# Graph attention block on eight cores: inverse roots by a ScalarE square root, pair scalings on ScalarE, separate banks at the end, and a new order

## What was changed

Each function of VectorE that waits for its own earlier step is cut into one function per step, and ScalarE's copy of the transposed attention into its two halves; the lists of all engines get a new order. The first inverse root of runs 3 and 4 and the second of runs 2, 3 and 4 become a square root on ScalarE (which adds epsilon as its bias) and a reciprocal on VectorE; the others stay a power on GpSimd. One small square root ahead of them brings the table. The last scaling of runs 0, 1 and 2 moves from VectorE to ScalarE, for which VectorE makes a column of minus mean times root. The hidden product of runs 3 and 4 gets a bank for each half, with a relu for each half, and the output of these runs another bank. `rows3` is loaded after the inputs `x` instead of before two of them.

```diff
+NORM_ON_ACT = (0, 1, 2)
+ROOT_1, ROOT_2 = (3, 4), (2, 3, 4)
+H1_BANKS, FFN_BANKS = ((7, 7), (7, 7), (6, 6), (1, 2), (4, 5)), (7, 7, 6, 3, 2)
...
 # ScalarE
+            def norm_act(j):
+                act.wait_ge(nm2_ready, NORM_ON_ACT.index(j) + 1)
+                r = run_tiles(j)
+                for t in range(r.start, r.stop):
+                    last = s_.activation(xr[:, t], xr[:, t], ACT.Identity, bias=nm2[:, t:t + 1], scale=rs2[:, t:t + 1])
+                last.then_inc(y_scaled, 1)
+            def warm_root():
+                act.wait_ge(s_const_v, 3)
+                s_.activation(root_spare, eps_sb, ACT.Sqrt)
+            def root_1(j):
+                act.wait_ge(ln1[j], 3)
+                s_.activation(ve1[:, r], mv1[:, r, 1], ACT.Sqrt, bias=eps_sb).then_inc(root1_done, 1)
+            def root_2(j):
+                act.wait_ge(ln2[j], 2)
+                s_.activation(ve2[:, r], mv2[:, r, 1], ACT.Sqrt, bias=eps_sb).then_inc(root2_done, 1)
             def relu(j):
+                if SUM_ON_PE[j]:
+                    for ft in range(FT):
+                        act.wait_ge(h1_done, h1_count(j, ft))
+                        s_.activation(h1[:, run_tiles(j), ft], h1_place(j, ft), ACT.Relu, bias=b1_sb[:, ft:ft + 1]).then_inc(h1_relu, 1)
...
 # ScalarE, end of its list
             ot_copy(3)
             o_exps(4)
             relu(3)
+            warm_root()
             ot_copy(4)
             relu(4)
+            root_1(3)
+            norm_act(1)
+            root_2(2)
+            root_1(4)
+            norm_act(2)
+            root_2(3)
+            root_2(4)
...
 # VectorE
+            def inverse_v2(j):
+                dve.wait_ge(root2_done, ROOT_2.index(j) + 1)
+                v_.reciprocal(rs2[:, r], ve2[:, r]).then_inc(inv2_v, 1)
+            def shift_2(j):
+                v_.scalar_tensor_tensor(nm2[:, r].unsqueeze(2), mv2[:, r, 0:1], -1.0, rs2[:, r].unsqueeze(2), ALU.mult, ALU.mult).then_inc(nm2_ready, 1)
...
 # VectorE, end of its list
             o_finish(4)
-            norm_2(1)
+            stats_1(3)
             gamma_1(2)
+            join_1(3)
             residual_1(2)
+            gamma_1(3)
             stats_2(2)
-            stats_1(3)
-            gamma_1(3)
+            inverse_v1(3)
             stats_1(4)
+            join_2(2)
+            join_1(4)
             residual_1(3)
+            inverse_v2(2)
             gamma_1(4)
+            shift_2(2)
+            inverse_v1(4)
             stats_2(3)
             residual_1(4)
+            join_2(3)
             stats_2(4)
-            norm_2(2)
+            join_2(4)
+            inverse_v2(3)
             norm_2(3)
+            inverse_v2(4)
             norm_2(4)
...
 # TensorE
             def ffn_add(j):
                 pe.wait_ge(ob_done, j + 1)
-                pe.wait_ge(h1_relu, j + 1)
-                mm(ps[:, RUN_BANKS[j], 0:O], ident, o_b2[:, RUNS[j][0]], start=True, stop=False)
+                if j == 3:
+                    pe.wait_ge(h_elu, HD * CHUNKS)
+                else:
+                    pe.wait_ge(h1_relu, h1_count(3, 1))
+                mm(ps[:, FFN_BANKS[j], 0:O], ident, o_b2[:, RUNS[j][0]], start=True, stop=False)
...
 # TensorE, end of its list
             ffn_in(3)
+            ffn_add(3)
+            ffn_out(3)
             out_transpose(4)
-            ffn_add(3)
+            ffn_add(4)
             ffn_in(4)
-            ffn_out(3)
-            ffn_add(4)
             ffn_out(4)
...
 # GpSimd, end of its list
             add_b2(4)
-            inverse_2(2)
-            inverse_1(3)
-            inverse_1(4)
-            inverse_2(3)
-            inverse_2(4)
```

More of the change, by code:

```diff
@@ L192, in run_tiles, with h1_count, h1_place @@
             return slice(RUNS[j][0], sum(RUNS[j]))
+        def h1_count(j, ft):
+            return sum(FT if SUM_ON_PE[i] else 1 for i in range(j)) + (ft + 1 if SUM_ON_PE[j] else 1)
+        def h1_place(j, ft):
+            n = RUNS[j][1] * P
+            return ps[:, H1_BANKS[j][ft], 0:n] if SUM_ON_PE[j] else ps[:, H1_BANKS[j][ft], ft * n:(ft + 1) * n]
         def run_before(j):
@@ L436, in pt_high @@
                     act.wait_ge(y_done, FT * T * (c - 2))
-                for odd in range(2):
-                    copy(att_part(u, 0, odd), att_psum(u, odd)).then_inc(pt_hi, 1)
+                copy(att_part(u, 0, odd), att_psum(u, odd)).then_inc(pt_hi, 1)
             def pt_copy():
@@ L528, in ot_copy @@
                 copy(oT[:, run_tiles(j)].rearrange("p t i n -> p (t i n)"), ps[:, RUN_BANKS[j], 0:RUNS[j][1] * O]).then_inc(ot_out, 1)
-            def relu(j):
[L531 to L535, removed]
+            def norm_act(j):
[9 more added lines that the diff above has]
+                act.wait_ge(ln1[j], 3)
+                r = run_tiles(j)
+                s_.activation(ve1[:, r], mv1[:, r, 1], ACT.Sqrt, bias=eps_sb).then_inc(root1_done, 1)
+            def root_2(j):
+                act.wait_ge(ln2[j], 2)
+                r = run_tiles(j)
+                s_.activation(ve2[:, r], mv2[:, r, 1], ACT.Sqrt, bias=eps_sb).then_inc(root2_done, 1)
+            def relu(j):
+                if not SUM_ON_PE[j]:
+                    act.wait_ge(h1_done, h1_count(j, 0))
+                    for ft in range(FT):
+                        last = s_.activation(h1[:, run_tiles(j), ft], h1_place(j, ft), ACT.Relu, bias=b1_sb[:, ft:ft + 1])
+                    last.then_inc(h1_relu, 1)
+                else:
+                    for ft in range(FT):
+                        act.wait_ge(h1_done, h1_count(j, ft))
+                        s_.activation(h1[:, run_tiles(j), ft], h1_place(j, ft), ACT.Relu, bias=b1_sb[:, ft:ft + 1]).then_inc(h1_relu, 1)
             act.dma_start(a_sb, a_rows).then_inc(s_arow, 16)
@@ L597, in _ @@
             pt2_copy(0)
-            h_exps(2, 0)
+            h_high(1, 3)
             exp_1(4)
             o_exps(0)
+            w_copy(1, 0)
+            h_exps(2, 0)
+            w_copy(1, 1)
+            h_ramp(2, 0)
+            ot_copy(0)
             h_exps(2, 1)
-            h_ramp(2, 0)
-            pt_high(4)
+            pt_high(4, 0)
+            h_high(2, 0)
             h_ramp(2, 1)
-            ot_copy(0)
-            w_copy(1, 0)
+            relu(0)
             h_exps(2, 2)
+            h_ramp(2, 2)
+            pt_high(4, 1)
+            h_high(2, 1)
+            h_high(2, 2)
             h_exps(2, 3)
[L609 to L613, removed]
+            scores_2(1)
             h_ramp(2, 3)
-            h_high(2, 2)
+            exp_2(1)
             y_high(3, 0)
+            pt2_copy(1)
+            y_high(3, 1)
+            o_exps(1)
             h_high(2, 3)
[L618 to L622, removed]
             h_exps(3, 0)
             h_ramp(3, 0)
-            o_exps(1)
             h_exps(3, 1)
+            h_ramp(3, 1)
             w_copy(2, 1)
-            h_ramp(3, 1)
+            ot_copy(1)
+            w_copy(2, 0)
+            h_exps(3, 2)
             h_high(3, 0)
-            h_exps(3, 2)
+            h_ramp(3, 2)
+            relu(1)
             h_high(3, 1)
-            ot_copy(1)
             scores_2(2)
-            h_ramp(3, 2)
             h_exps(3, 3)
             exp_2(2)
-            relu(1)
             h_ramp(3, 3)
@@ L773, in xt_low, with pt_low @@
                 v_.tensor_sub(xT0_lo, xT[:, 0], xT0_hi.bitcast(F32)).then_inc(xt0_lo_s, 1)
[L775 to L778, removed]
+            def pt_low(u, odd):
+                dve.wait_ge(pt_hi, 2 * (u - T) + odd + 1)
+                v_.tensor_sub(att_part(u, 1, odd), att_psum(u, odd), att_part(u, 0, odd).bitcast(F32)).then_inc(pt_lo, 1)
             def y_low(c, ft):
@@ L823, in ffn_sum, with inverse_v1, partial_statistics, join_statistics @@
             def ffn_sum(j):
-                return lambda t: ps[:, RUN_BANKS[j], 0:O] if SUM_ON_PE[j] else z_all[:, t]
-            def statistics(j, ln, before, src, st, mv, ve):
+                return lambda t: ps[:, FFN_BANKS[j], 0:O] if SUM_ON_PE[j] else z_all[:, t]
+            def inverse_v1(j):
                 r = run_tiles(j)
-                for t in range(r.start, r.stop):
+                dve.wait_ge(root1_done, ROOT_1.index(j) + 1)
+                v_.reciprocal(rs1[:, r], ve1[:, r]).then_inc(inv1_v, 1)
+            def inverse_v2(j):
+                r = run_tiles(j)
+                dve.wait_ge(root2_done, ROOT_2.index(j) + 1)
+                v_.reciprocal(rs2[:, r], ve2[:, r]).then_inc(inv2_v, 1)
+            def partial_statistics(j, ln, src, st):
+                for t in range(*run_tiles(j).indices(TILES)):
                     last = v_.bn_stats(st[:, t], src(t))
                 last.then_inc(ln, 1)
+            def join_statistics(j, ln, before, st, mv):
                 dve.wait_ge(ln, before + 1)
-                v_.memset(spare, 0.0)
-                for t in range(r.start, r.stop):
+                v_.memset(spare[:, 3 * j + before:3 * j + before + 1], 0.0)
```

(140 more changed lines are left out.)

294 lines of the change are left out of this document (158 added, 136 removed).

## The computation

```python
def gat_heads(x, adj, W, a):
    Wh = einsum('bnf,hfo->bhno', x, W)
    e = leaky(f1[..., None] + f2[..., None, :])       # f1, f2: Wh times the halves of a
    e = where(adj > 0, e, -1e9)
    return einsum('bhnm,bhmo->bhno', softmax(e), Wh)

h   = elu(gat_heads(x, adj, W_heads, a_heads))         # 4 heads of 256
out = elu(gat_heads(concat(h), adj, W_out, a_out))     # 1 head of 256
y   = relu(out @ w1 + b1) @ w2 + b2 + out
g   = (y - mean(y)) / sqrt(var(y) + 1e-5) * gamma + beta
x   = layernorm(x + g)                                 # (v - mean) / sqrt(var + 1e-5)
```

## The kernel as it stood

| | before |
|---|---|
| device time, median of 3 | 112.83 us (112.4 to 113.04) |
| the profiled execution's own time | 112.79 us |
| its span, slowest core | 111.0 us (cores 109.6 to 111.0) |
| TensorE busy | 98.9 us, 89% |
| VectorE busy | 86.9 us, 78% |
| ScalarE busy | 73.6 us, 66% |
| GpSimd busy | 60.7 us, 55% |
| chain that ended last | TensorE 62%, VectorE 16%, ScalarE 10% |
| mean granted TensorE clock | 0.971 to 0.983 over the cores |

### Its profile

The page is one execution under the profiler, slowest core; times in us unless marked ns, Lnnn a source line. Parts: engine busy times, 40 slices in busy tenths (PEclk is TensorE's granted clock), DMA queues, the critical chain, the costliest instruction groups (busy, mean ns, idle before and its releaser), DMA issues.

```text
span 111.0 us, 2076 instructions; the slowest of 8 cores (109.6 to 111.0 us)
## 1 busy us (share of the span) xinstructions
PE 98.9 (89%) x702; PEld 91.2 (82%) x702; DVE 86.9 (78%) x249; ACT 73.6 (66%) x155; POOL 60.7 (55%) x56
## 2 busy tenths in 40 slices
PE   4998999999999999999999999999999998979000
PEld 4897988997999997999999999999979995756000
DVE  3299267986987967779996896899568799899990
ACT  4332639999997499995769978487996267532000
POOL 4073309579889999980048694003848610551550
PEclk9999999999999999999999999999999999999985
DMA  2989999991000000000000000000001000002005
GB/s 43 276 247 321 303 341 358 344 322 68 0 0 6 3 0 0 0 0 6 0 0 0 6 0 0 0 0 0 9 22 75 0 3 0 0 0 100 0 0 189
DMA packets 3195, 8.44 MB, mean 76 GB/s; under 512 B 360, under 2 KB 624, under 8 KB 2928
## 3 DMA queue, kind: packets, MB, share of 16 engines
q1 hardware_dynamic: 3168, 8.29, 23.1%
q10 hardware_dynamic: 16, 0.01, 0.1%
HBM read 7.25 MB, written 1.05 MB: 75 GB/s over the span
## 4 chain that ended last, share of the span: by engine, by line
PE 62%; DVE 16%; ACT 10%; issue 4%; DMA 2%; POOL 2%; DVEq 0%; POOLq 0%
PE ps L1165 6%; PE ps L1159 6%; PE ps L1160 6%; PE ps L1121 6%; PE ps L1133 5%; PE ps L1132 5%; PE ps L1140 5%; PE ps L1236 3%; PE ps L1022 3%; DVE xr L875 2%; PE ps L1201 2%; DVE z_all L865 2%; DMA a_sb<-in_a_rows 2%; DVE st L830 2%; ACT Wo_hi L394 2%
## 5 line engine op out<-in xcount | busy, mean ns | idle before, releaser
L311 POOL TENSOR_TENSOR h_lo<-h_full,h_hi 128x512 fp32r<-128x512 f32 x16 | 21.1, 1331 | 12.8 <-ACT h_hi L394 12.8
L1159 PE MATMUL ps<-Wo_hi,h_hi 128*128 128x256 f32 x64 | 16.5, 288 | 0.0
L1160 PE MATMUL ps<-Wo_lo,h_hi 128*128 128x256 f32 x64 | 16.1, 281 | 0.0
L788 DVE SCALAR_TENSOR_TENSOR h_full<-h_full,ps 128x512 f32<-128x512 f32 x16 | 10.9, 685 | 4.8 <-ACT h_full L475 4.6
L320 POOL TENSOR_TENSOR place_x<-place_x,rows_sb 128x512 f32<-128x512 f32 (+1 forms) x5 | 5.4, 1078 | 13.5 <-issue 7.4
L1159 PEld LDWEIGHTS ps<-Wo_hi,h_hi 128*128 128x128 f32 x64 | 12.0, 188 | 0.1
L1132 PE MATMUL ps<-Y_hi,W_hi 128*128 128x256 f32 x48 | 12.2, 284 | 0.0
L1160 PEld LDWEIGHTS ps<-Wo_lo,h_hi 128*128 128x128 f32 x64 | 12.1, 188 | 0.0
L1165 PE MATMUL ps<-Wo_hi,h_lo 128*128 128x256 f32 x64 | 12.1, 295 | 0.0
L1133 PE MATMUL ps<-Y_hi,W_lo 128*128 128x256 f32 x48 | 12.0, 282 | 0.0
L470 ACT ACTIVATE h_full<-ps 128x512 f32<-128x512 f32 x16 | 9.3, 599 | 3.5 <-PE ps L1140 3.3
(11 more groups left out here) (131 smaller groups left out, 287.4 us busy)
## 6 DMA issues: line engine op xcount, KB each, us to landing
place_x<-in_x_nodes SPq DMA_DIRECT2D x3, 512.0 KB, 13.1
place_xT<-in_x_cols SPq DMA_DIRECT2D x4, 256.0 KB, 8.1
place_Wo<-in_W_out SPq DMA_DIRECT2D x1, 1024.0 KB, 9.5
xr<-in_x_rows SPq DMA_DIRECT2D x1, 1024.0 KB, 16.6
place_W<-in_W SPq DMA_DIRECT2D x3, 256.0 KB, 5.3
out<-xr SPq DMA_DIRECT2D x3, 256.0 KB, 2.0
w_sb<-in_w SPq DMA_DIRECT2D x1, 512.0 KB, 14.7
rows_sb<-in_rows SPq DMA_DIRECT2D x1, 384.0 KB, 11.9
```

What stands on the lines that cost most here:

```text
L311: g_.tensor_sub(h_lo[:, h], h_full[:, h], h_hi[:, h].bitcast(F32)).then_inc(h_lo_s, 1)
L788: v_.scalar_tensor_tensor(h_full[:, h], h_full[:, h], -1.0, ps[:, h], ALU.mult, ALU.max).then_inc(h_elu, 1)
L1159: mm(place, h_hi[:, h, n], Wo_hi[:, h * OT + i], start=h == 0 and i == 0, stop=False)
L1160: mm(place, h_hi[:, h, n], Wo_lo[:, h * OT + i], start=False, stop=False)
```

## Measured

The kernel now needs 1.5% less time.

The changed kernel took 111.4 us (median of 15 runs, 110.62 to 113.62) against 112.99 us (median of 15, 112.40 to 116.15) for the kernel before. The ratio is 0.985 with a 95% interval of 0.982 to 0.988, so it is 1.7 us faster (0.0153 x 113).

What follows compares the result with a forecast made beforehand. The prediction took TensorE to bound the middle (counted as no gain) and VectorE the end. From 112.8 us it took 2.0 to 2.6 us off, predicting 110.4 us, range 108.9 to 111.8 us.

Steps and rivals of the forecast that it cites:

- The end is bound by VectorE: From 85 us VectorE works 13.81 of 15 us, then 7.82 of 11; the change makes it about 2.0 us shorter.
- the four scalings: End, VectorE: the pair scaling at 97.99 (1.14 us) and two of four scalings at 106.94 (say 0.7 us) leave it.
- the shift columns: End, VectorE: two added small operations of about 0.17 us, counted against the work taken away.
- The latency behind the last product: After 102.54 us: two statistics passes, two ScalarE roots, reciprocals and scalings make about 3.4 us, ending at 105.9 against 108.3.
- The table load: Before the last transposed tile's copy: 1.28 us, giving back most of about 0.6 us from own banks and halved relu.
- the new order of the projections and head products: Middle, said to be bound by TensorE: no product is removed, so only small stalls can return; counted as nothing.
- its sentence on the other side: Strongest opposing case: repeated table loads (2 x 1.28 us) and a middle TensorE stall of 1.5 us, giving 114.2 us.

Runs made afterwards that it cites:

- run 3: Not a follow-up run: the kernel's feed-forward run on tile 6, the next to last of runs 0 to 4; no time of its own as a kernel.
- run 2: Not a follow-up run: the kernel's feed-forward run on a pair of tiles, ahead of the last two runs; no time of its own as a kernel.

## Looking back

### Why the prediction was right in direction and size, and which step failed

**The main cause of the measured outcome.** The kernel is 1.7 us faster because the end is 2.6 us shorter and the middle 1.4 us longer (about 0.6 us are gained ahead of the first `Y_lo`: the median core is 1.8 us shorter, 108.6 against 110.4 us). The end is shorter because VectorE, which bounds it, has less to do and finds the last products in time in banks of their own. From ScalarE's last exponential of an attention output to the last scaling it takes 9.54 us instead of 11.75, and 0.4 us less from there to the end. With the old order everywhere but at the end, the kernel took 110.35 us against 112.94 (ratio 0.975); with the new order but none of the end operations it took 115.85 us (1.024).

**The end is bound by VectorE, right, but not by it alone.** The prediction took 2.0 us of VectorE's work away and let the end follow, for 2.0 to 2.6 us. The sum came out. But the work is worth its full time only with the separate banks beside it: the roots and scalings alone on the kernel before shortened the stages behind the last exponential by 1.0 us only, since the last product ended 0.88 us later and VectorE waited 0.67 us for tile 6. The time of the slowest core did not fall at all (113.8 against 113.53 us): in eight of its ten runs some core showed a lower granted clock (0.967 or less), and such cores were 1.6 us longer than the others. The banks alone brought nothing (113.12 against 113.53 us, stages equal within 0.2 us), since VectorE came to the last tile 1.5 us after it was ready. Together, with run 3's statistics put first on VectorE, they gave 2.2 us.

**The parts.** Putting the roots back on GpSimd made the changed kernel 1.2 us slower by the ratios; 0.90 us lie between the last product and the last scaling, about what two roots of 0.6 to 0.75 us instead of 0.3 make, and 0.2 us came back behind it (the median core is 0.8 us longer). Putting two pair scalings back on VectorE made it 1.3 us slower, of which 0.59 us lie ahead of the last scaling (1.84 us were forecast for the four scalings, less 0.34 for the shift columns; the rest, it seems, found idle room in the list) and 0.47 us behind it, with the store: the prediction had no term for a pair's store that leaves earlier.

**The latency behind the last product was mis-sized.** Forecast was 3.4 us and an end of VectorE at 105.9 us if the last product ends at 102.54; it measured 4.11 us. Between the last tile's statistics (102.11 us on core 7) and its residual (104.01 us) VectorE also serves run 3 and run 2: a join, a residual, a reciprocal, a shift column, a statistic. The last product was 0.55 us earlier, not level, and made up for most of that.

**The table load was placed right and its price was over-sized.** The prediction let it give back most of 0.6 us. With the banks it costs nothing: with the roots back on GpSimd and no such load the last product is the same 5.43 us behind the last exponential, since TensorE has tile 6's output to work on and then waits 0.31 us for GpSimd's sum on the last tile in either kernel. (The banks alone give 5.22 us, without that wait.) With one bank for each run the load costs 0.88 us (6.86 against 5.98), as TensorE waits 0.8 to 0.9 us for the copy behind it. One load of 1.28 us came, not several: Copy, Relu and Identity ran behind the first square root without another. The Trainium skill, page "ScalarE: Activation LUTs", section "Table sets: the hidden batching unit", says that exp and sqrt are in different sets and that copy, relu and identity are in every set; the trace agrees, with one table load in the kernel before and two in the one after.

**The step that failed: "the new order of the projections and head products can return only small stalls, and I count nothing for it".** It lost 1.4 us. All cores of the changed kernel have 64.67 us (within 0.13 us) from the first `Y_lo` to the last exponential, the kernel before 63.25, and TensorE waits 1.42 us for one `Y_lo` there. The prediction had such a stall (1.5 us) only in its sentence on the other side. That the total still lay in the range is in part luck: the 0.6 us ahead of the first `Y_lo`, for which it had nothing either, gave back some of the 1.4. The new order puts GpSimd's sum of beta (4.61 us) where VectorE adds epsilon to a two-column tile; that small operation then takes 2.37 us instead of 0.17 and ends with the sum of beta (69.16 and 69.13 us), and two `Y_lo` stand behind it. With the sum of beta back at its earlier place the hold and this wait went away, but a multiply on VectorE was then held for 3.28 us (42.81 to 46.09, the sum of beta to 45.95) and the kernel got slower still, 112.89 us. So a GpSimd instruction can hold a VectorE one until it ends, and the new order met the longest of them either way. The old order met shorter ones only: in the kernel before such a multiply took 0.82 us instead of 0.29 behind a GpSimd instruction of 1.29 us, and nothing was held by the sum of beta. The Trainium skill, page "SBUF — State Buffer", section "Who interferes with whom", says that VectorE and GpSimd share a pair of ports, that the instruction which takes it first keeps the other out until its own end, that a `tensor_scalar` can need the pair in a two-port mode, that an operation with two SBUF inputs collides with a GpSimd instruction that reads SBUF, and that one with at most one SBUF input, outside those modes, does not. The trace agrees: the held operations are a `tensor_scalar` in SBUF and a multiply of two SBUF tiles, while `h_full`, which has an operand in PSUM, took its 0.69 us beside the same sum in the kernel before.

What stays open: how much of the 1.4 us a place for the sum of beta between such operations would return in the new order, and which part of the change brings the first chunk forward. In all six kernels with the new order the median core is 0.5 to 0.7 us shorter than its stages behind the first `Y_lo` account for, in the three without it at most 0.13 us; these six also load `rows3` later, and the two were not separated. The profiles agree (first `Y_lo` at 31.6 to 32.0 us in five kernels with the new order, 32.1 to 32.6 us in four without), save for that of the changed kernel itself (32.9 us, single cores up to 34.6).

### What to carry to other kernels

Where two engines hand the last tiles back and forth, relieving one of them alone can bring little: separate banks alone measured 0.999 and less VectorE work alone 1.002 (its stages 1.0 us shorter), both with a list that uses them 0.975. Compare stages between events that every core has, since there they agree within 0.2 us where spans scatter by 2 us; that is how a loss of 1.4 us in the middle shows beneath a gain of 2.6 us at the end. Before a long elementwise instruction of GpSimd is moved in an order, look at which VectorE instructions it will lie beside: those that read both operands from SBUF, or scale within SBUF, may wait for its end.

### What the runs showed of the hardware that I had not expected

- A VectorE instruction on 128x2 elements took 2.37 us, and one on 128x128 took 3.28 us, each ending within 0.15 us of a GpSimd instruction of 4.6 us that had begun before it; alone they take 0.17 and 0.29 us. The profile counts the hold as busy time of the held instruction.
- The end of the span came 2.3 to 2.5 us behind the last scaling where run 2's scaling was on ScalarE, and 2.7 to 3.1 us where it was on VectorE right ahead of the last ones. The last store landed 1.9 to 2.2 us behind the last scaling in the first case, 2.35 to 2.7 us in the second.
- With one bank for each of the last runs and the square roots kept, TensorE waited 0.8 us for the copy behind the table load on every core; on one core the granted clock was then half of full speed for 3.4 us, which made the last product 1.5 us later, and on the other seven it stayed at full speed.
